# Two feed-forward layers with a quantised hidden tensor: layer norms at other steps, residual additions one at a time, and half of the scalings of y on GpSimd

**Trace summary.** How to read it: one execution, slowest core, us unless ns; L and a number is a source line. 1 busy time by engine, 2 the same in 40 slices (tenths; PEclk the granted TensorE clock), 3 DMA queues, 4 the chain that set the end, 5 groups by cost and what they waited for, 6 DMA issues and landing times. The chain is left out here.

```text
span 3199.8 us, 55797 instructions; the slowest of 8 cores (3190.7 to 3199.8 us)
## 1 busy us (share of the span) xinstructions
PE 2818.6 (88%) x14456; PEld 1331.4 (42%) x14456; DVE 2221.9 (69%) x3415; ACT 2307.9 (72%) x3131; POOL 783.2 (24%) x911
## 2 busy tenths in 40 slices
PE   0466999999997996799989999999999997899998
PEld 0143444344342442344434444444444444443443
DVE  7889999998997882232135556666665656999893
ACT  2898776766765661434579999999999994767672
POOL 1123443533533210000021111111111111454220
PEclk9989999999998998899999999999999998999999
DMA  7700112211211123633244433333333432001101
GB/s 243 213 21 27 47 40 68 53 41 40 64 50 40 27 54 96 207 102 97 66 111 132 124 100 99 92 102 97 102 93 94 105 91 77 28 34 42 59 27 66
DMA packets 135516, 261.45 MB, mean 82 GB/s; under 512 B 29096, under 2 KB 63016, under 8 KB 135210
## 3 DMA queue, kind: packets, MB, share of 16 engines
q1 hardware_dynamic: 134054, 257.66, 28.5%
q10 hardware_dynamic: 1156, 0.22, 0.0%
HBM read 202.65 MB, written 55.17 MB: 81 GB/s over the span
## 5 line engine op out<-in xcount | busy, mean ns | idle before, releaser
L1733 ACT ACTIVATE p3et<-p3sc 128x820 bf16<-128x820 f32 (+1 forms) x1056 | 817.8, 884 | 25.2 <-DVE p3sc L1580 16.6
L1639 PE MATMUL p3av<-p3et,p3vx 128*128 128x410 bf16 (+1 forms) x2560 | 654.9, 337 | 34.3 <-DVE p3avs L1469 33.9
L1625 PE MATMUL p3sc<-p3qd,p3kd 128*128 128x410 bf16 (+1 forms) x2560 | 651.4, 335 | 15.2 <-DMA p3qd<-qscr 10.5
L658 PE MATMUL f1psA<-T,f1big 128*128 128x512 fp8e4 x2048 | 489.4, 381 | 12.9 <-ACT f1big L869 9.8
L860 ACT ACTIVATE f1cv<-f1H,cbsb,cwsb 128x512 f32<-128x512 f32 x256 | 207.8, 812 | 240.7 <-DVE f1H L547 231.1
L1580 DVE TENSOR_TENSOR p3sc<-p3sc,p3strip 128x410 f32<-128x410 f32 (+17 forms) x432 | 201.9, 467 | 248.2 <-PE p3sc L1625 237.4
L935 POOL COPY f1small<-f1H 128x2 f32<-128x2 f32 x224 | 235.3, 1051 | 520.5 <-DVE f1H L547 418.4
L1765 POOL COPY p3vx<-V 128x2048 bf16<-128x2048 bf16 x80 | 151.6, 1896 | 792.9 <-PE p3av L1639 792.7
L1639 PEld LDWEIGHTS p3av<-p3et,p3vx 128*128 128x128 bf16 x2560 | 240.4, 97 | 250.1 <-issue 67.2
L1625 PEld LDWEIGHTS p3sc<-p3qd,p3kd 128*128 128x128 bf16 x2560 | 216.5, 97 | 280.0 <-issue 168.7
L658 PEld LDWEIGHTS f1psA<-T,f1big 128*128 128x128 f16 x2048 | 190.0, 97 | 266.6 <-issue 62.8
(11 more groups left out here) (200 smaller groups left out, 4176.0 us busy)
## 6 DMA issues: line engine op xcount, KB each, us to landing
p3kd<-kscr SPq DMA_DIRECT2D x160, 256.0 KB, 4.0
f1big<-w SPq DMA_DIRECT2D x64, 512.0 KB, 7.0
p3strip<-sscr SPq DMA_DIRECT2D x64, 359.0 KB, 4.5
f1big<-x SPq DMA_DIRECT2D x64, 256.0 KB, 4.7
x1s<-f1big SPq DMA_DIRECT2D x64, 256.0 KB, 4.6
p2in<-x1s SPq DMA_DIRECT2D x32, 512.0 KB, 4.6
f1xin<-x SPq DMA_DIRECT2D x27, 512.0 KB
kscr<-p2st SPq DMA_DIRECT2D x64, 128.0 KB, 2.7
```

The lines of the kernel that those rows point to most:

```text
L658: ins = tensor.matmul(ps, yq[:, 512 * c + 128 * k:512 * c + 128 * (k + 1)], T2[:, 1024 * c + 512 * h:1024 * c + 512 * (h + 1)], start=Fals ...
L1625: ins = tensor.matmul(sc[n % 3][:, 512 * i:512 * i + qw], kd[s][:, c:c + 128], qd[s][i][:, 0:qw], start=True, stop=True)
L1639: ins = tensor.matmul(av[:, 0:qw], vx[b % 2][:, 128 * kt:128 * (kt + 1)], et[n % 4][:, QW * i:QW * i + qw], start=(t == 0 and i == 0), sto ...
L1733: scalar.activation(dst, src, AF.Exp).then_inc(expd.h, expd.up())
```

**Old kernel.**

| | us |
|---|---|
| median of 3 executions | 3239.28 (3203.57 to 3274.92) |
| the profiled execution | 3201.57 |
| its span, slowest core | 3199.8 |
| PE busy in the span | 2818.6 (88%) |
| ACT busy | 2307.9 (72%) |
| DVE busy | 2221.9 (69%) |
| POOL busy | 783.2 (24%) |

**Computes.**

```python
x = x + 0.5 * ffn(layernorm(x), w1, conv_w, conv_b, w2)
x = x + attn(layernorm(x), Wq, Wk, Wv, Wo, rel_bias_table)
x = x + 0.5 * ffn(layernorm(x), w1, conv_w, conv_b, w2)

def act_quant(x):      # per token, to 8 bits
    scale = 127.0 / jnp.clip(jnp.max(jnp.abs(x), axis=-1, keepdims=True), 1e-05)
    return jnp.clip(jnp.round(x * scale), -128, 127) / scale
def weight_quant(w):   # to -1, 0, 1
    scale = 1.0 / jnp.clip(jnp.mean(jnp.abs(w)), 1e-05)
    return jnp.clip(jnp.round(w * scale), -1, 1) / scale
def bit_linear(x, w):
    return jnp.einsum('bsd,hd->bsh', act_quant(x), weight_quant(w))
def ffn(x, w1, conv_w, conv_b, w2):
    h = bit_linear(x, w1)                                        # 1024 -> 4096
    h = silu(depthwise_conv1d(h, conv_w, conv_b))                # 3 taps along the tokens
    return bit_linear(h, w2)                                     # 4096 -> 1024
```

**Change tried.** Layer norms start at steps 0, 2, 20 and 22 instead of 0, 7, 14 and 21; two input tiles and two sets of the small columns take the place of one. The residual additions come one a step, at steps 22 to 25 and 6 to 9; for that the down-projection runs its four blocks of 128 tokens each one step later than the one before, the residual tiles are two instead of four, and the loop is three steps longer. Of the 16 pairs of y the even ones are scaled by VectorE as before, the odd ones by GpSimd, issued one step earlier than before, behind that step's copies of the carried columns.

```diff
@@ -218,33 +218,34 @@
             off[0] += n32
             return a
 
+        o_x = take(D)
         o_uq = take(ND * P // 2)
         o_m, o_e1, o_y = take(512), take(P), take(YR * 512)
-        o_yq, o_xr, o_s2 = take(NC * 256), take(4 * 512), take(512)
+        o_yq, o_xr, o_s2 = take(NC * 256), take(2 * 512), take(512)
         assert off[0] <= 32768
         uqT = [ph.sb("uqT0", [128, ND * P], BF16)[:, :], bigb[:, 2 * o_uq:2 * o_uq + ND * P]]
         uqT = [u.rearrange("p (f c) -> p f c", c=P) for u in uqT]
         e1bc = [ph.sb("e1bc0", [128, P], F32)[:, :], big[:, o_e1:o_e1 + P]]
         M = big[:, o_m:o_m + 512]
         s2bc = big[:, o_s2:o_s2 + 512]
-        xres = [big[:, o_xr + 512 * i:o_xr + 512 * (i + 1)] for i in range(4)]
+        xres = [big[:, o_xr + 512 * i:o_xr + 512 * (i + 1)] for i in range(2)]
         yq = big16[:, 2 * o_yq:2 * o_yq + NC * 512]
-        xin = ph.sb("xin", [128, D], F32)
+        xin = [big[:, o_x:o_x + D], ph.sb("xin", [128, D], F32)[:, :]]
         xfirst = T1.ap().bitcast(F32)
 
         def xtile(i):
 
             if startup and i < 5:
...
@@ -289,7 +291,12 @@
         NT = 4 * NG + 1
 
         def landed(i):
-            return xfd[i] if i < len(xfd) else xild
+            return xfd[i] if i < len(xfd) else xild[i % 2]
+
+        def lnt(name, i):
+
+            w = {"bn6": 12, "mv": 2}.get(name, 1)
+            return sm[name][:, w * (i % 2):w * (i % 2) + w]
 
         def rows_of(i):
@@ -308,8 +315,8 @@
             g, ct = divmod(n, 32)
             out = []
             if g + 1 < NG:
-                for j in range(4):
-                    i, s = 4 * (g + 1) + j + 1, ct - 7 * j
+                for j, at in enumerate((0, 2, 20, 22)):
+                    i, s = 4 * (g + 1) + j + 1, ct - at
                     if 0 <= s < 9 and (i >= pre or s >= 7):
                         out.append((i, s))
...
+        LASTN = NS + A + 37
 
...
@@ -338,20 +347,20 @@
                                    in_=u[:, :, 512 * g + 1:512 * g + 513]
                                    ).then_inc(ul[g % 2].h, ul[g % 2].up(16))
 
-                def load_res(g, h, k):
-                    m = 8 * g + 4 * h + k
-                    if m >= 4:
-                        sync.wait_ge(xsv[k].h, xsv[k].at(16 * (m // 4)))
+                def load_res(u):
+                    g, h, k = u // 8, u // 4 % 2, u % 4
+                    if u >= 2:
+                        sync.wait_ge(xsv[u % 2].h, xsv[u % 2].at(16 * (u // 2)))
                     t = 512 * g + 128 * k
-                    sync.dma_start(out=xres[k], in_=xsrc[t:t + 128, 512 * h:512 * (h + 1)]
-                                   ).then_inc(xrl[k].h, xrl[k].up(16))
-
-                def store_res(g, h):
-                    for k in range(4):
-                        t = 512 * g + 128 * k
-                        sync.wait_ge(xod.h, xod.at(8 * g + 4 * h + k + 1))
-                        sync.dma_start(out=xdst[t:t + 128, 512 * h:512 * (h + 1)],
-                                       in_=xres[k]).then_inc(xsv[k].h, xsv[k].up(16))
+                    sync.dma_start(out=xres[u % 2], in_=xsrc[t:t + 128, 512 * h:512 * (h + 1)]
+                                   ).then_inc(xrl[u % 2].h, xrl[u % 2].up(16))
+
+                def store_res(u):
+                    g, h, k = u // 8, u // 4 % 2, u % 4
+                    t = 512 * g + 128 * k
+                    sync.wait_ge(xod.h, xod.at(u + 1))
+                    sync.dma_start(out=xdst[t:t + 128, 512 * h:512 * (h + 1)],
+                                   in_=xres[u % 2]).then_inc(xsv[u % 2].h, xsv[u % 2].up(16))
 
                 if startup:
                     for c in range(NC):
@@ -372,23 +381,24 @@
                     if n % 32 == 0 and g + 1 < NG:
                         if g + 1 < PG:
                             load_u(g + 1)
-                        else:
+                        elif g + 1 == max(PG, 1):
                             load_x(4 * g + 5)
+                            load_x(4 * g + 6)
                     for i, s in ln_at(n):
-                        if s == 6 and i >= pre and i < 4 * (g + 2):
-                            load_x(i + 1)
+                        if s == 6 and i >= pre and i + 2 < NT:
+                            load_x(i + 2)
                     tg, o = tail(n)
-                    if o == 10 and 0 <= tg < NG:
-                        if startup and tg == 0:
+                    if o == 10 and tg == 0:
+                        if startup:
                             sync.wait_ge(ternd.h, ternd.at(2 * NC))
-                        for k in range(4):
-                            load_res(tg, 0, k)
-                    if o == A + 17 and 0 <= tg < NG:
-                        store_res(tg, 0)
-                        for k in range(4):
-                            load_res(tg, 1, k)
-                    if o == A + 1 and 0 <= tg - 1 < NG:
-                        store_res(tg - 1, 1)
+                        load_res(0)
+                        load_res(1)
+                    for xg, h, at in ((tg, 0, A + 17), (tg - 1, 1, A + 1)):
+                        if 0 <= o - at < 4 and 0 <= xg < NG:
+                            u = 8 * xg + 4 * h + o - at
+                            store_res(u)
+                            if u + 2 < 8 * NG:
+                                load_res(u + 2)
                 for s in xsv:
                     sync.wait_ge(s.h, s.n)
...
@@ -401,38 +411,39 @@
                     r = rows_of(i)
                     if s == 0:
                         vector.wait_ge(landed(i).h,
-                                       landed(i).at(16 if i < base else 16 * (i - base + 1)))
+                                       landed(i).at(16 if i < base else
+                                                    16 * ((i - base) // 2 + 1)))
                         vwait()
                         for j in range(2):
-                            vector.bn_stats(sm["bn6"][:r, 6 * j:6 * j + 6],
+                            vector.bn_stats(lnt("bn6", i)[:r, 6 * j:6 * j + 6],
                                             xtile(i)[:r, 512 * j:512 * (j + 1)]
                                             ).then_inc(vs.h, vs.up())
                     elif s == 1:
                         vwait()
-                        if i > pre:
-                            vector.wait_ge(xcd.h, xcd.at(i - pre))
-                            vector.wait_ge(rsd.h, rsd.at(i - pre))
...
                     elif s == 4:
                         k = i % 8
                         vector.wait_ge(rsd.h, rsd.at(i - pre + 1))
                         vwait()
-                        vector.tensor_scalar(sm["acol"][:r, k:k + 1], sm["amx"][:r, 0:1],
-                                             sm["rs"][:r, 0:1], 1e-5, AL.mult, AL.max
+                        vector.tensor_scalar(sm["acol"][:r, k:k + 1], lnt("amx", i)[:r, 0:1],
+                                             lnt("rs", i)[:r, 0:1], 1e-5, AL.mult, AL.max
                                              ).then_inc(vs.h, vs.up())
                         vwait()
-                        vector.reciprocal(sm["rec"][:r, 0:1], sm["acol"][:r, k:k + 1]
+                        vector.reciprocal(lnt("rec", i)[:r, 0:1], sm["acol"][:r, k:k + 1]
                                           ).then_inc(vs.h, vs.up())
                         vwait()
-                        if i > pre:
-                            vector.wait_ge(q16d.h, q16d.at(i - pre))
-                        vector.tensor_scalar(sm["fcol"][:r, 0:1], sm["rec"][:r, 0:1], -127.0,
-                                             sm["rs"][:r, 0:1], AL.mult, AL.mult
+                        if i > pre + 1:
+                            vector.wait_ge(q16d.h, q16d.at(i - pre - 1))
+                        vector.tensor_scalar(lnt("fcol", i)[:r, 0:1], lnt("rec", i)[:r, 0:1], -127.0,
+                                             lnt("rs", i)[:r, 0:1], AL.mult, AL.mult
                                              ).then_inc(fcd.h, fcd.up())
                     elif s == 5:
                         e1col(i)
@@ -507,16 +518,16 @@
                     if startup and 34 <= n + 34 < 2 * NC:
                         tern_clip(n + 34)
                     for xg, h, at in ((tg, 0, A + 16), (tg - 1, 1, A)):
-                        if o == at and 0 <= xg < NG:
-                            vector.wait_ge(mm2d.h, mm2d.at(32 * xg + 16 * (h + 1)))
-                            for k in range(4):
-                                m = 8 * xg + 4 * h + k
-                                vector.wait_ge(xrl[k].h, xrl[k].at(16 * (m // 4 + 1)))
-                                c = 4 * (xg % 2) + k
-                                vector.scalar_tensor_tensor(
-                                    xres[k], psA[:, 512 * k:512 * (k + 1)],
-                                    sm["e2"][:, c:c + 1], xres[k], AL.mult, AL.add
-                                ).then_inc(xod.h, xod.up())
```

(99 more changed lines are left out.)

**Effect.** Slower: a run takes 2.3% more time than it did.

The changed kernel is slower: the ratio to the kernel before is 1.0232, 95% interval 1.0188 to 1.0276. It took 3277.69 and 3278.27 us where the kernel before took 3203.57 and 3203.61 us, so it lost some 75 us, and the interval does not settle whether that is over 2%. (The medians, 3370.86 and 3221.45 us, also hold executions in which one die ran at a lower clock; those are compared nowhere here.)

What follows compares the result with a forecast made beforehand. It took VectorE to bound the steps that scale y and TensorE the others. Its terms, 40 - 48 - 10, made a small loss within noise; it predicted 3245 us, between 3170 and 3325, within 2% at 0.56.

Steps and rivals of the forecast that it cites:

- 40 us gained and 58 lost: Whole kernel: 40 us from moved layer norms, against 48 us from GpSimd's scalings and 10 us from carried columns.
- The residual additions are worth a few us either way: Both FFNs: spreading the residual additions over steps changes the time by only a few us, faster or slower.
- Moving one and a half layer norms a group out of the packed stretch: Eight groups: layer norms of an estimated 3.2 us each go to steps with VectorE gaps, gaining 5 us a group, 40 us.
- the packed stretch: The 16 scaling steps of each 32-step group, where VectorE has no gap: 4.48 us a step against TensorE's 3.46.
- GpSimd gets in between VectorE's operations: Odd-pair scalings: GpSimd enters during VectorE's PSUM read, then blocks it; plus 0.6 us in each of 80, 48 us lost.
- 10 us more for the carried columns: GpSimd's queue: copies of the carried columns wait behind its scaling, losing an estimated 10 us.
- If GpSimd hardly blocked VectorE: Strongest rival, scaling steps: most fall to TensorE's pace, some 90 us less, 3150 us; faster by over 2% got 0.19.
- 1.0 us a step as the most that could be had: Ceiling for 16 scaling steps a group: at most 1.0 us each, about 16 us a group, some 160 us over ten.

Runs made afterwards that it cites:

- The run with fills: Kernel before, odd pairs' scaling left out: GpSimd instead fills each pair's tile three times with a constant; 3187 to 3193 us, ratio 0.9961.

**Why the prediction was half right.**

The forecast was 3245 us, between 3170 and 3325 us, with a change of less than 2% most likely; the kernel takes 3278 us, 2.3% slower (1.9 to 2.8%). The time lies in the range, but the largest cost was not in the forecast. Its terms, 40 us gained and 58 lost, add up to a loss of 18 us, which on the 3203 us of before gives 3221 us. So the 3245 us do not follow from the terms, and that they lie nearer to the measured time is luck.

**The main cause of the loss is the order of transfers in the sync queue.** The layer norms' new places put the loads of their next tiles at steps 6, 8, 26 and 28, in among the residual stores of steps 7 to 10 and 23 to 26, and in a step the load stands first. At step 8 it waits for ScalarE, and the store behind it is issued 6.2 us after its addition ended (564.78 to 570.97 us); with only two tiles for the residual the next load has to wait until that store has landed; and VectorE, with TensorE behind it, stands for 5 us once in most groups, and for 23.6 us behind the load of the first FFN's last tile, which has 127 rows. With the order of two blocks swapped and nothing else, the changed kernel took 3221 us instead of 3278: 57 of the 75 us. Some of it only changed its place: the kernel before stood 18.0 us for the same 127-row tile, in the layer norm. The second cost is GpSimd's scaling. Where each part was taken back alone, the time fell by 57 us (order) and by 38 us (scaling); with both it fell by 92 us.

The terms of the forecast, one by one:

- *The residual additions are worth a few us either way.* This step failed. Spread with two tiles in the kernel before, they cost 21 us (3224), of which 13 go with four tiles (3211); together with the moved layer norms, 57 us more. The prediction counted what the additions take on VectorE and asked neither when a tile comes free nor what stands ahead of its store in the queue.
- *Moving one and a half layer norms a group out of the packed stretch gains 40 us, 5 us in each of eight groups.* The sum came out, in part by luck. With the scalings on VectorE and the queue's order mended, the kernel with both the new places and the spread additions took 3186 us, the one with the spread additions alone 3224: 38 us. But 18.0 of these are the wait for the 127-row tile, which the second kernel still has in its layer norm and the first has not, as its load goes out 14 steps ahead instead of one. The relief that was forecast is smaller: four groups of the first FFN took 126.4 to 127.0 us with the spread additions alone and 123.4 to 123.7 with the new places too, 3 us each and not 5.
- *GpSimd gets in between VectorE's operations and then holds those with two SBUF inputs, so a scaling there costs VectorE 1.8 us where it worked 1.2, with 10 us more for the carried columns: 58 us lost.* The mechanism was right in its main part. A convolution tap, a VectorE operation of 0.74 us with two SBUF inputs, that met a scaling ended 0.54 us behind it (at 584.35 and 583.81 us) and so took 2.83 us, while a scaling on GpSimd took 2.33 us at least and 2.89 in the median, where 2.4 at most was estimated. The price of the whole was set too high: with the scaling alone the kernel before lost 43 us, 0.45 us for each of 96 scalings and not 0.6, and within the change it cost 38 us, or 35 with the queue's order mended. Whether any of this is the carried columns stays open. When GpSimd filled tiles for as long without reading, ScalarE waited 46 us for the columns and the kernel took 3190 us, 13 less than before, so they are not what made it slower; but in one step of that kernel VectorE stood for 1.18 us behind such a wait, so they may have kept it from gaining more.
- *If GpSimd hardly blocked VectorE, some 90 us less.* The run with fills is this case for the scaling alone, and it gained 13 us. The forecast took 1.0 us a step as the most that could be had, for 4.48 us where VectorE sets the pace against 3.46 where TensorE does. But it read this from a step that also held a layer norm's column operations. They begin at 605.24 us (L425 below), and the tap behind them starts 0.82 us later, at 606.06. A step with a scaling and no layer norm took 3.66 us before (1085.17 to 1088.83 us), 0.2 us over TensorE's pace:

```profile
605.24 0.20 DVE L425 TENSOR_SCALAR f1small<-f1small 128x1 f32<-128x1 f32 x1
...
606.06 0.75 DVE L526 SCALAR_TENSOR_TENSOR f1cv<-f1H,cwsb,f1cv 128x512 f32<-128x512 f32 x1
...
1085.17 0.68 DVE L547 TENSOR_TENSOR f1H<-f1psM,f1big 128x512 f32<-128x512 f32 x1
...
1087.03 1.22 DVE L596 TENSOR_TENSOR f1big<-f1big 128x1024 f32<-128x1024 f32 x1
...
1088.83 0.68 DVE L547 TENSOR_TENSOR f1H<-f1psM,f1big 128x512 f32<-128x512 f32 x1
```

  A group of the second FFN that has no layer norm took 112.2 us before and 110.7 with the fills, which is 32 steps at TensorE's 3.46: no more is to be had there. In the groups with layer norms VectorE was not all that held the stretch: in the first FFN of the run with fills it waited 49 us for ScalarE's |y|, 21 before.

The sum from the runs, each term the difference between two of them: 21 (spread, two tiles) - 38 (layer norms' places, the 127-row tile among them) + 35 (GpSimd) + 57 (order) = 75 us. The forecast had +58 and -40 and nothing for the rest; mis-sized above all was the term of the residual additions and their tiles, which was near 0 in it and 78 us on the chip.

The Trainium skill, "SBUF — State Buffer", section "Who interferes with whom", says that a VectorE instruction with two SBUF inputs contends with a GpSimd instruction that reads SBUF, not with one that only writes it. The two runs with GpSimd at work on the odd pairs in the kernel before agree: in the first FFN convolution taps took up to 2.83 us beside the scaling, and none over 0.755 us beside fills.

**What to carry to other kernels.**

The sync queue issued its transfers in its program's order, and a wait in it held what stood behind (here a store, for 6.2 us): so list for each step what it waits for, and put what frees a buffer ahead of what only prefetches. Two changes to such a queue can meet, and cost more together than apart; look at the steps on which their waits fall. Before work is handed to GpSimd, count how long its operation reads SBUF (2.9 us here) and set it against the two-input operations of VectorE that it will stop, not against VectorE's busy time. And where a step is read for what one operation costs in it, look for a step of the same kind without the others.

**What was not expected of the hardware.**

A GpSimd operation that only writes, three fills of 0.95 us on a 128x1024 float32 tile, did not lengthen VectorE's two-input taps (0.755 us at most in the first FFN), although one that reads stopped them for up to 2.1 us.

The load of the last tile, 508 KB in 127 rows, ran at about 27 GB/s, and the store issued behind it landed after 22.6 us instead of the usual 3.1. The view of transfers in the kernel after, 965 to 987 us:

```profile
GB/s 0 7 7 22 15 30 52 30 22 30 22 30 30 22 30 171 324 26 30 22 30 22 30 22 30 30 22 30 22 30 22 30 22 30 22 30 22 30 22 26
```

The Trainium skill, "DMA: Bandwidth & Descriptors", section "Why a DMA increments its semaphore by 16 and not by 1", states that a transfer of 127 partitions on a hardware queue, as this one, goes to one of the 16 engines. The trace agrees with it in the rate: 27 GB/s is about a fifteenth of the 395 GB/s that full tiles reached in the best slice between 560 and 582 us.
